# Window attention and MLP on one core: order of SyncE's transfers, earlier loads of x1, weights loaded by rows

## The edit

SyncE's order within a turn becomes: the spreads r_k, r_q, r_a, the eight copies of v, the store of x1, the load of x (three turns ahead in place of two). The MLP's first six tiles of x1 get SBUF of their own; each is loaded once its own part of x1 is stored, the first four behind attention's turn 65. The MLP's pairs of PSUM banks start at another bank, and its first steps wait only for the bank in question. The weights of qkv and fc1 are loaded by rows, repeated four times, and transposed by a matmul with the identity. The first attention turns stand among the setup instructions on each engine.

```diff
@@ -38,11 +38,12 @@
 SETS = TILES * 2
 BLOCKS = 2 * WS
 VW = (BLOCKS + 1) * N
-X_LEAD, LAST_LAG = 2, 5
+X_LEAD, LAST_LAG = 3, 5
 XT_RING = 7
 A_LAG = 4
 F_RING, X_RING = 18, 18
 WORK_SLOTS = 33
+X_FIRST = 6
 GROUP = 6
 MLP_LAG = 12
 MLP_LEAD = 4
@@ -93,6 +94,7 @@
         "c_fold_head": (p[:, None] // HD == np.arange(32)[None] // 2).astype(np.float32),
         "c_fold_chan": (p[:, None] // C == np.arange(32)[None] // HD).astype(np.float32) / C,
         "c_chan_mean": same(C) / C,
+        "c_eye": eye,
         "c_center": eye - same(C) / C,
         "c_mask_rows_b": np.stack([(p // HD) % 2 == b for b in (0, 1)], 1).astype(np.float32),
         "c_mask_rows_ga": np.stack([p // N == j for j in range(2 * GROUPS)], 1).astype(np.float32),
@@ -138,8 +140,8 @@
         cst = {name: const_sb[0:rows, a:b] for name, (rows, a, b) in place.items()}
         row_sel, finish = sb("row_sel", [128, 64], BF16), sb("finish", [128, 256], BF16)
         wq, wk, wv = (sb(n, [128, 128]) for n in ("wq", "wk", "wv"))
-        W_COLS = 3 * C + HIDDEN + C
-        w_src = sb("w_src", [C, W_COLS])
+        qkv_nat, fc1_nat = sb("qkv_nat", [3 * C, GROUPS, C]), sb("fc1_nat", [HIDDEN, GROUPS, C])
+        proj_src = sb("proj_src", [C, C])
         wp_nat, wp = sb("wp_nat", [128, 128]), sb("wp", [128, 128])
         qk_cols = sb("qk_cols", [128, 2 * C])
         w1 = sb("w1", [4 * C, HIDDEN])
@@ -191,7 +193,12 @@
         vblk = placed[:, KSIZE:].rearrange("p (u n s c) -> p u n s c", u=2, n=BLOCKS + 1, c=N)
 
         mlp_buf, mlp_work = taker(placed, (KSIZE + VSIZE) // COLS), taker(work, WORK_SLOTS)
-        m_x, m_y, Y = mlp_work(X_RING), mlp_work(2), mlp_work(2)
+        m_x_first, m_x_rest, m_y, Y = sb("m_x_first", [128, X_FIRST, COLS]), mlp_work(X_RING - X_FIRST), mlp_work(2), mlp_work(2)
+
+        def m_x(s):
+            n = s % X_RING
+            return m_x_first[:, n, :] if n < X_FIRST else m_x_rest[:, n - X_FIRST, :]
+
         m_f, hid = mlp_buf(F_RING), mlp_buf(2 * GROUPS)
         m_sq, m_r, m_t = mlp_buf(2), mlp_buf(3), mlp_buf(2)
         log_var, root = sb("log_var", [128, 128]), sb("root", [128, 3, 128])
@@ -228,16 +235,6 @@
             return 0 <= t - lag < STEPS
 
         def attn_loads(eng, t):
-            if on(t, -X_LEAD):
-                s = t + X_LEAD
-                wait(eng, "xT_ready", s - 1)
-                eng.dma_start(X[:, s % 2, :], x_steps[bass.ds(s, 1)].rearrange("o p f -> (o p) f")
-                              ).then_inc(S[f"x_in{s % 2}"], 16)
-            if on(t, LAST_LAG):
-                s = t - LAST_LAG
-                wait(eng, "x1_ready", s + 1)
-                eng.dma_start(x1_dram[bass.ds(s, 1)].rearrange("o p n -> (o p) n"), x1[:, s % 2, :]
-                              ).then_inc(S[f"x1_stored{s % 2}"], 16)
             spread = lambda first: roots[first:first + 32, t % 2, :].unsqueeze(1).broadcast_to([32, 4, COLS])
             if on(t, 0):
                 wait(eng, "roots_ready", t + 1)
@@ -258,6 +255,16 @@
                     eng.dma_start(vblk[n * N:(n + 1) * N, s % 2, n, :, :].rearrange("p s c -> p (s c)"),
                                   v_sb[jw * N:(jw + 1) * N, s % 3, a, :, :, :].rearrange("p j s c -> p (j s c)")
                                   ).then_inc(S[f"v_in{s % 2}"], 16)
+            if on(t, LAST_LAG):
+                s = t - LAST_LAG
+                wait(eng, "x1_ready", s + 1)
+                eng.dma_start(x1_dram[bass.ds(s, 1)].rearrange("o p n -> (o p) n"), x1[:, s % 2, :]
+                              ).then_inc(S[f"x1_stored{s % 2}"], 16)
+            if on(t, -X_LEAD):
+                s = t + X_LEAD
+                wait(eng, "xT_ready", s - 1)
+                eng.dma_start(X[:, s % 2, :], x_steps[bass.ds(s, 1)].rearrange("o p f -> (o p) f")
+                              ).then_inc(S[f"x_in{s % 2}"], 16)
 
         def attn_pe(eng, t):
             cols = lambda i: slice(i * 128, (i + 1) * 128)
@@ -535,7 +542,7 @@
                 last.then_inc(S["q_placed"], 1)
 
         def h_pair(n):
-            return bank[:, 2 * (n % 3):2 * (n % 3) + 2, :]
+            return bank[:, 2 * ((n + 2) % 3):2 * ((n + 2) % 3) + 2, :]
 
         f_bank, var_bank = bank[:, 6, :], bank[:, 7, 0:128]
 
@@ -547,13 +554,15 @@
         def mlp_loads(eng, t):
             s = t + MLP_LEAD
             if 0 <= s < STEPS:
-                if s == 0:
+                if s < X_FIRST:
+                    wait(eng, f"x1_stored{s % 2}", 16 * (s // 2 + 1))
+                if s == X_FIRST:
 
                     wait(eng, "x1_stored0", 16 * (STEPS // 2))
                     wait(eng, "x1_stored1", 16 * (STEPS // 2))
                 wait(eng, "my_done", s + 1 - X_RING)
                 wait(eng, "h_ready", 2 * (s - 5))
-                eng.dma_start(m_x[:, s % X_RING, :], x1_dram[bass.ds(s, 1)].rearrange("o p n -> (o p) n")
+                eng.dma_start(m_x(s), x1_dram[bass.ds(s, 1)].rearrange("o p n -> (o p) n")
                               ).then_inc(S[f"m_in{s % 6}"], 16)
             m = group_due(t)
             if m is not None:
@@ -571,15 +580,21 @@
             if t < STEPS:
                 wait(eng, f"m_in{t % 6}", 16 * (t // 6 + 1))
                 for p in range(2):
+                    if t == 0:
+                        wait(eng, "p_ready", 2 * STEPS)
+                        wait(eng, "aev_done", STEPS)
+                    if t == 1 and p == 0:
+                        wait(eng, "ln_done", STEPS + A_LAG)
                     wait(eng, "gelu_done", 2 * t + p - 2)
                     for g in (2 * p, 2 * p + 1):
                         mm = nc.tensor.matmul(h_pair(2 * t + p)[:, g % 2, :], w1[32 * g:32 * g + 32, :],
-                                              m_x[32 * g:32 * g + 32, t % X_RING, :], start=True, stop=True)
+                                              m_x(t)[32 * g:32 * g + 32, :], start=True, stop=True)
                     mm.then_inc(S["h_ready"], 1)
             s = t - 1
             if 0 <= s < STEPS:
 
                 wait(eng, "gelu_done", 2 * (s + 1))
+                wait(eng, "on_ready", 2 * STEPS)
                 wait(eng, "f_copied", s)
                 for g in range(GROUPS):
                     mm = nc.tensor.matmul(f_bank[32 * g:32 * g + 32, :], w2[:, :], hid[:, 4 * (s % 2) + g, :],
@@ -649,23 +664,24 @@
             if 0 <= s < STEPS:
                 wait(eng, "h_ready", 2 * (s + 1))
                 carrier(eng)
-                nc.gpsimd.tensor_scalar(m_x[:, s % X_RING, :], m_x[:, s % X_RING, :], ones[:, 0:1], y_shift[:, 0:1],
+                nc.gpsimd.tensor_scalar(m_x(s), m_x(s), ones[:, 0:1], y_shift[:, 0:1],
                                         ALU.mult, ALU.add).then_inc(S["mx_shifted"], 1)
             s = t - MLP_LAG
             if 0 <= s < STEPS:
                 wait(eng, "mx_shifted", s + 1)
                 wait(eng, "mt_done", s + 1)
                 wait(eng, "y_ready", s - 1)
-                nc.gpsimd.tensor_tensor(m_y[:, s % 2, :], m_t[:, s % 2, :], m_x[:, s % X_RING, :], ALU.add
+                nc.gpsimd.tensor_tensor(m_y[:, s % 2, :], m_t[:, s % 2, :], m_x(s), ALU.add
                                         ).then_inc(S["my_done"], 1)
 
 
         col_inputs = [None, inputs["L0_conv_qkv_b"][2 * C:3 * C], inputs["L0_conv_proj_b"],
                       inputs["L0_conv_norm1_g"], inputs["L0_conv_norm1_b"], inputs["L0_conv_norm2_g"],
                       inputs["L0_conv_norm2_b"], inputs["L0_conv_fc2_b"]]
-        weights = [(w_src[:, 0:3 * C], inputs["L0_conv_qkv_w"].rearrange("o c -> c o")),
-                   (w_src[:, 3 * C:3 * C + HIDDEN], inputs["L0_conv_fc1_w"].rearrange("o c -> c o")),
-                   (w_src[:, 3 * C + HIDDEN:], inputs["L0_conv_proj_w"]),
+        repeat = lambda w: w.unsqueeze(1).broadcast_to([w.shape[0], GROUPS, C])
+        weights = [(qkv_nat[:, :, :], repeat(inputs["L0_conv_qkv_w"])),
+                   (fc1_nat[:, :, :], repeat(inputs["L0_conv_fc1_w"])),
+                   (proj_src[:, :], inputs["L0_conv_proj_w"]),
                    (w2_nat[:, :], inputs["L0_conv_fc2_w"]),
                    (ls_in[:, :], inputs["L0_conv_logit_scale"].rearrange("h a b -> h (a b)")),
                    (fc1_b[:, :], inputs["L0_conv_fc1_b"].rearrange("(c o) -> c o", o=1))]
@@ -688,14 +704,20 @@
                 sp.dma_start(X[:, t, :], x_steps[t]).then_inc(S[f"x_in{t}"], 16)
             load_all(sp, weights, "const_in")
 
+            attn_loads(sp, -1)
+            attn_loads(sp, 0)
+            sp.wait_ge(S["pool_zeros"], 1)
+            attn_loads(sp, 1)
             sp.wait_ge(S["setup_dve"], 7)
             for h in range(HEADS):
                 sp.dma_start(bias_q[(h % 2) * N:(h % 2 + 1) * N, (h // 2) * N:(h // 2 + 1) * N],
                              bias_heads[h:h + 1, :].rearrange("o (q m) -> o q m", m=N)).then_inc(S["bias_in"], 16)
-            sp.wait_ge(S["pool_zeros"], 1)
-            for t in range(STEPS + LAST_LAG):
```

(30 more changed lines are left out.)

## What the kernel has to compute

```python
xs = roll(x, (-8, -8), axis=(1, 2));  xw = windows_of_4x4(xs)          # (windows, 16, 32)
q, k, v = heads(xw @ qkv_w.T + qkv_b)                                  # k has no bias
qn, kn = q / norm(q), k / norm(k)
attn = softmax(qn @ kn.T * exp(min(logit_scale, log(100))) + 16 * sigmoid(bias_table) + mask)
a = roll(unwindow((attn @ v) @ proj_w.T + proj_b), (8, 8))
x1 = x + layernorm(a) * norm1_g + norm1_b
h = gelu(x1 @ fc1_w.T + fc1_b) @ fc2_w.T + fc2_b
y = x1 + layernorm(h) * norm2_g + norm2_b
```

## Where the time went without the edit

| | before |
|---|---|
| median of 3 runs | 1044.84 us (1039.58 to 1048.57) |
| the profiled execution, its time and its span | 1051.43 us, span 1049.8 us |
| busy share of the span: PE, VectorE (DVE), ScalarE (ACT), GpSimd (POOL) | 83%, 81%, 64%, 77% |
| chain that ended last, by engine | DMA 39%, DVE 31%, PE 10%, issue 9%, SyncE's issuing (SPq) 7% |
| its longest links | DMA work<-roots 26%, DMA placed<-root_scratch 10%, DVE L496 8% |
| spreads of the roots (work<-roots) | 192 transfers of 256 KB, 4.6 us from issue to landing |

### Its profile

The page is one execution under the profiler, slowest core; times in us unless marked ns, Lnnn a source line. Parts: engine busy times, 40 slices in busy tenths (PEclk is TensorE's granted clock), DMA queues, the critical chain, the costliest instruction groups (busy, mean ns, idle before and its releaser), DMA issues.

```text
span 1049.8 us, 30124 instructions
## 1 busy us (share of the span) xinstructions
PE 869.6 (83%) x11228; PEld 476.6 (45%) x11292; DVE 852.9 (81%) x1585; ACT 674.8 (64%) x1017; POOL 811.3 (77%) x969
## 2 busy tenths in 40 slices
PE   2799999999999999899998998989773988878740
PEld 2365555565565565556555555555440222222210
DVE  1569898899898888888888898898762489999985
ACT  0456666766676676666676666766652888888750
POOL 4287888888788888878888897888840369989895
PEclk9899999999999999999999999999985999999985
DMA  6245556556655655555565565555523368888865
GB/s 50 63 108 133 141 135 146 144 127 154 143 130 142 142 138 131 148 145 128 145 144 133 127 149 139 136 125 143 128 63 120 93 184 250 250 249 248 243 193 180
DMA packets 108168, 154.60 MB, mean 147 GB/s; under 512 B 36824, under 2 KB 38264, under 8 KB 108024
## 3 DMA queue, kind: packets, MB, share of 16 engines
q1 hardware_dynamic: 90068, 135.78, 51.3%
q0 software_dynamic: 17584, 16.90, 6.4%
q10 hardware_dynamic: 372, 0.00, 0.1%
HBM read 51.11 MB, written 34.28 MB: 81 GB/s over the span
## 4 chain that ended last, share of the span: by engine, by line
DMA 39%; DVE 31%; PE 10%; issue 9%; SPq 7%; POOL 2%; ACT 1%; DVEq 0%; POOLq 0%; another core or an unknown queue 0%; ACTq 0%
DMA work<-roots 26%; DMA placed<-root_scratch 10%; DVE work L496 8%; DVE work L492 6%; DVE work L480 4%; SPq L245 4%; DVE work L438 3%; DVE rdenm L429 3%; PE bank L576 2%; SPq L239 2%; DVE rden L424 2%; DMA y<-work 2%; PE bank L585 2%; PE bank L286 1%; DVE work L637 1%
## 5 line engine op out<-in xcount | busy, mean ns | idle before, releaser
L532 POOL TENSOR_SCALAR placed<-work,const_sb 128x512 f32<-128x512 f32 x512 | 416.9, 833 | 15.0 <-DVE work L480 15.0
L525 POOL TENSOR_SCALAR km<-work,rows_scale 128x512 f32<-128x512 f32 x128 | 108.4, 859 | 125.5 <-DVE work L477 125.5
L301 PE MATMUL bank<-placed,km 128*32 128x128 f32 x4096 | 192.4, 277 | 3.2 <-POOL placed L532 3.2
L286 PE MATMUL bank<-placed,work 128*32 128x144 f32 x4096 | 161.4, 291 | 18.3 <-DVE work L438 17.6
L606 ACT ACTIVATE placed<-bank,fc_b 128x1024 f32<-128x1024 f32 x128 | 134.6, 1113 | 42.3 <-PE bank L576 42.2
L301 PEld LDWEIGHTS bank<-placed,km 128*32 128x32 f32 x4096 | 150.4, 110 | 23.9 <-issue 19.6
L286 PEld LDWEIGHTS bank<-placed,work 128*32 128x32 f32 x4096 | 123.5, 110 | 76.2 <-ACT work L384 47.2
L370 ACT ACTIVATE work<-work 128x512 f32<-128x512 f32 x64 | 40.4, 631 | 147.8 <-DVE work L455 147.8
L363 ACT ACTIVATE row_exp<-bank 128x512 bf16<-128x512 f32 x128 | 75.0, 586 | 80.2 <-PE bank L301 80.2
L512 POOL TENSOR_TENSOR work<-work 128x256 f32<-128x256 f32 x128 | 92.7, 737 | 23.2 <-DVE work L449 23.2
L659 POOL TENSOR_TENSOR work<-placed,work 128x512 f32<-128x512 f32 x64 | 80.8, 1263 | 28.6 <-DVE placed L631 27.4
(11 more groups left out here) (114 smaller groups left out, 1616.1 us busy)
## 6 DMA issues: line engine op xcount, KB each, us to landing
work<-roots SPq DMA_DIRECT2D x192, 256.0 KB, 4.6
work<-x SPq DMA_DIRECT2D x64, 256.0 KB, 3.5
placed<-v_sb SPq DMA_DIRECT2D x512, 32.0 KB, 2.3
x_scratch<-work SPq DMA_DIRECT2D x64, 256.0 KB, 2.3
work<-x_scratch SPq DMA_DIRECT2D x64, 256.0 KB, 5.4
placed<-root_scratch POOLq DMA_DIRECT2D x64, 256.0 KB, 6.8
y<-work SPq DMA_DIRECT2D x64, 256.0 KB, 5.1
root_scratch<-root SPq DMA_DIRECT2D x11, 64.0 KB
```

Of the source, the lines that this page charges most:

```text
L286: mm = nc.tensor.matmul(bank[32 * g:32 * g + 32, 6 + n // 2, (n % 2) * VW:(n % 2 + 1) * VW], P[:, half, n * 128 + g * 32:n * 128 + g * 32 ...
L301: mm = nc.tensor.matmul(s_ps[half][32 * jw:32 * jw + 32, cols(n)], km[:, s % 2, w, :, :].rearrange("p a m -> p (a m)"), qblk[:, s % 2, w, ...
L525: last = nc.gpsimd.tensor_scalar(km[:, s % 2, :, a, :], kn.rearrange("p (w m) -> p w m", m=N), rows_scale[:, a:a + 1], 1.0, ALU.mult, ALU. ...
L532: last = nc.gpsimd.tensor_scalar(qblk[:, s % 2, :, j * N:(j + 1) * N], qn.rearrange("p (w n) -> p w n", n=N), cst["c_mask_rows_ga"][:, j:j ...
```

## Measured

Change in run time: -3.7%.

The changed kernel takes 1005.2 us (median of 4 runs, 1002.62 to 1008.96) against 1044.59 us for the kernel before on the same chip: ratio 0.9628, 95% interval 0.9576 to 0.968. The forecast was 970 us with 942 to 1004 as range; the direction held, but the measured 39 us are about half of the forecast 75. Executions over 1.5% above the fastest of their kernel are left out of the ratios: of four each, 1001.79 and 1003.21 us with VectorE's shorter product, and 1025.39 us with the MLP's early loads held back.

What follows compares the result with a forecast made beforehand. The prediction took the spread of the roots, held behind the store of x1, to bound attention's step, with TensorE and VectorE limiting the gain. 1044.8 - 50 - 13 - 11 = 971 us, given as 970; range 942 to 1004 us.

Steps and rivals of the forecast that it cites:

- The main cause: Attention step: the first spread of the roots waits 2.90 us behind the store of x1, on a two-step loop; at most 1.45 us a step.
- The floor of the step: Attention: TensorE and VectorE stop the gain at 10.6 us a step, from 11.48; 0.88 us over some 57 steps is 50 us.
- The start: Setup: row loads and interleaved first steps bring the first q eviction (35.52 us) forward by perhaps 16 us; 13 us counted.
- the issue of 5.99 us: Setup: SyncE spends 5.99 us on issuing one transposed weight load.
- The change of stage: Attention to MLP: with six tiles loaded ahead, TensorE can start behind the last projection; 11 us gained.
- The feared slower end: SyncE's queue, with v's copies before x1's store, becomes the longest loop: 11.9 us a step, ending near 1046 or 1060; slower: 0.03.
- 50, 13 and 11 us: Forecast gains by stage: attention's steps 50 us, the start 13 us, the change of stage 11 us; the MLP keeps its pace.

## Review

### Why the prediction had the direction right and the size wrong

**The main cause, held.** The forecast said that the spreads of the roots left SyncE late because they stood behind the store of x1, and that this wait lay on the loop that sets attention's step. Moving SyncE's transfers alone, in the kernel before, took it from 1051.48 to 1016.67 us (ratio 0.9674, 0.9624 to 0.9725); the step went from 11.48 to 10.90 us and no other stage got shorter by more than 0.3 us. That is 3.3%, where the whole change brings 3.7% on another chip. The trace shows the wait itself: in the step read for the forecast the roots were done 2.90 us before the first spread was issued (2.88 in the mean), in the changed kernel 0.07 us in the step shown (0.23 in the mean). The Trainium skill's page "DMA: Bandwidth & Descriptors" (section "Anatomy of one DMA — SWDGE (gpsimd) path") says that a DMA's semaphore waits happen on the issuing sequencer and not on the DMA engines. This case agrees, with those 2.90 us in which a ready transfer stood behind another one's wait.

**The floor of the step, failed.** The forecast let the step fall to 10.6 us, TensorE's busy time in a step of the kernel before, and so counted 0.88 us a step and 50 us in all. The step came out at 10.92 us, and attention gained 35.8 us. Busy time was the wrong floor on two counts.

It is no bound: in turns 4 to 6 the q projections start at 66.32, 76.66 and 87.00 us, 10.34 us apart, which is less than the 10.60 us that TensorE was "busy" in a step. The kernel before has the same stretch, 10.34 us apart:

```profile
66.72 1.12 PE L312 MATMUL bank<-work,wq 128*128 128x512 f32 x2
...
77.06 1.12 PE L312 MATMUL bank<-work,wq 128*128 128x512 f32 x2
...
87.40 1.12 PE L312 MATMUL bank<-work,wq 128*128 128x512 f32 x2
```

The Trainium skill's page "Perfetto Trace Analysis" (section "Identifying the Most-Contended Engine") says that the busy share of matmuls is no good measure of how near TensorE is to its limit, as pipelined instructions look smaller in a trace; this trace agrees that it is no measure, with 10.34 against 10.60, but here the busy time is larger than the pace and not smaller, and the measurement decides.

And even its true pace is not what the step keeps to. The next turn takes 10.97 us, and then turns of 10.72 and 11.07 us follow each other. From turn 5 on VectorE has the layer norm and the addition of x1 (995 and 1,400 ns) between its two halves of scaling the values, and the next turn's eviction of q behind them. TensorE's output projection, the next value matmuls and hence VectorE's next first half wait for that, by ScalarE's logarithm (26 of 53 steps, 11.9 us) or by GpSimd's addition (28 steps, 13.5 us).

The chain of the changed kernel shows this loop, which takes two steps, 528.76 to 550.55 us, 10.90 us a step (start us, us, what):

```profile
528.76 0.60 PE bank L282 x2
529.36 0.86 PE bank L340 x2
...
541.04 1.16 PE bank L293 x32
542.22 0.37 DVE rden L431
...
544.68 1.02 DVE work L499
545.73 1.40 DVE work L503
547.12 0.28 DVE rden L431
...
548.55 0.67 DVE work L462
...
549.90 0.60 ACT shift L382
550.55 0.61 PE bank L282 x2
```

TensorE runs without a gap to 542.2, then the chain passes through VectorE for 7 us and returns through ScalarE. With ScalarE's logarithm put ahead of its square of q, which takes that link out, the step stayed at 10.86 us, since the way through GpSimd is as long: TensorE then waited for GpSimd in all 53 steps. Cutting VectorE's layer norm product from 512 columns to 16, 0.52 us, brought the step to 10.60 us in the mean and attention down by 21.0 us; neighbouring turns came to 10.34 and 10.62 us, each about 0.4 us shorter. So VectorE's work between its two halves is what holds the step above TensorE's 10.34 us. The chain above goes through VectorE only once in two steps and by itself would have got shorter by half of that; that both steps did fits the two ways of waiting, one step by ScalarE and the next by GpSimd, but no run takes them apart. Whether another order of VectorE's instructions gives the same, or the addition in the loop the rest, was not tried.

**The start, failed.** Turn 4 is the first in which TensorE has all of a turn's work, so its first q projection ends the start. The forecast had the first q eviction 16 us earlier and counted 13 us of it as gain. The eviction came 12.05 us earlier (23.47 us against 35.52), but turn 4 starts at 66.32 us against 66.72: a gain of 0.4 us. What had to be judged was the end of the bias chain, for which TensorE waits ahead of turn 3, and that was pushed back. SyncE reaches the bias transfers at 42.44 us, behind the spreads and eight copies of v of turn 1, though their source was ready at 37.8; VectorE begins the bias chain at 47.29 us, where it began at 31.59, and takes 6.0 us for it and not 3.9. So turn 3 starts at 53.33 us, only 3.65 us earlier than before (56.98). Then it takes 12.98 us, where it took 9.74, and loses 3.24 us of these again:

```profile
53.33 2.08 PE L319 MATMUL bank<-work,wq 128*128 128x512 f32 x2 [7.43 <-DVE placed L855]
...
66.32 1.12 PE L319 MATMUL bank<-work,wq 128*128 128x512 f32 x2
```

The same two matmuls take 2.08 us in turn 3 and 1.12 in turn 4. TensorE stood idle for the 7.43 us ahead of turn 3; in that wait, at 49.3 us, its granted clock fell to 0.50, the lower of its two levels (1.2 and 2.4 GHz), and it came back to 1.00 at 59.6 us, after TensorE had worked through the first 6.3 us of turn 3. The eight traces of this case agree: turn 3 takes 9.7 us with none of it at 0.50 (two traces), 10.56 us with 2.0 us, 11.10 with 3.3, and 12.3 to 13.0 with 5.8 to 6.4 (four). That it was the wait which brought the clock down is not shown, as no run moved the bias transfers alone.

With the setup in its old order and the weights still loaded by rows, turn 3 starts at 52.40 us and turn 4 at 62.96 us, in the one trace there is. So loading by rows won some 3.8 us, and mixing the first turns into the setup took 3.4 back: 0.9 ahead of turn 3, and 2.4 in it, of which 6.3 us ran at 0.50 with the mixing and 2.0 without. As the four traces with the mixed setup have turn 4 at 65.06 to 66.42 us, the 3.4 may be 2.1 to 3.5.

The forecast also named the wrong load: the issue of 5.99 us is that of the projection's weights, which were never transposed; it stands right behind the two transposed loads, the second of which took 4.98 us to issue. With the loads by rows these two issues take 0.56 and 0.97 us. These 9.4 us less of issuing brought the setup's first matmul forward by only 3.55 us (13.00 us against 16.55), as it then waited for the small vectors that ScalarE's queue loads, which landed at 12.96 us.

**The change of stage, held.** The forecast counted 11 us for the early loads of x1. The time from the last output projection to the first GELU fell from 19.28 to 8.26 us, by 11.0; with the loads held back until all of x1 is stored it was 19.99 us again. The MLP itself moved by 1.8 us between the two profiled executions; as the same MLP takes 235.0 to 244.3 us in five traces, that is no effect.

**The feared slower end, half seen.** The forecast named SyncE's own queue as the way to a slower kernel. It did become nearly full: it waited for the roots in only 31 of 53 steps, and came to them late or just in time in the other 22. But with half of the copies of v left out, and 3.5 us a step to spare, the step stayed at 10.9 us.

Added up by the stages, the forecast's 50, 13 and 11 us were 35.8, 0.4 and 11.0 in the profiled executions, with 1.8 in the MLP. These are 49.0 us against 39.4 between the medians, so the miss of the total is larger than the miss of its terms by what sets these two executions apart from the others, and no trace shows where that lies; the MLP's spread of 9 us between executions is as large.

### What to carry to other kernels

Where one queue issues all transfers in order, look for a transfer whose data are ready and that stands behind another one's wait: the distance from the producer's end to the issue, times the steps, shows how much there is to win (here 2.88 us a step, of which 0.56 came out). Take as the floor of what remains not the busy time of the fullest engine but a stretch of the same trace in which that loop runs undisturbed, and then look for what the disturbed steps have in the loop that those had not. And when early steps are mixed into a setup, follow the setup's last product: if its transfers come behind the early steps in the same queue, the gain is given back. Where TensorE stands idle for long, read its granted clock in what follows: here the turn behind the wait took 12.98 us and not 9.74.

### What had not been expected of the hardware

Issuing is a real cost of SyncE: in the step shown above its thirteen transfers fill 10.3 us of 10.92 (621.50 to 631.82 us, the eight copies of 32 KB 6.53 us of it). And cutting VectorE's product from 512 columns to 16 left 479 of 995 ns, so about half of that instruction's time, where it stands here, did not go with its columns.
